# Copies of the transposed probabilities on ScalarE: all at the head of a slot

**Trace summary.** How to read it: one execution, slowest core, us unless ns; L and a number is a source line. 1 busy time by engine, 2 the same in 40 slices (tenths; PEclk the granted TensorE clock), 3 DMA queues, 4 the chain that set the end, 5 groups by cost and what they waited for, 6 DMA issues and landing times.

```text
span 1109.2 us, 25763 instructions
## 1 busy us (share of the span) xinstructions
PE 1062.1 (96%) x9344; PEld 889.2 (80%) x9344; DVE 704.8 (64%) x1718; ACT 817.8 (74%) x2561; POOL 508.2 (46%) x553
## 2 busy tenths in 40 slices
PE   5999999999999899999999999999999999999998
PEld 4787888888788788788888888888877888788776
DVE  7767766666666376766666566765667656655553
ACT  6777877876686486877778777786788757777656
POOL 2444544544553254544545354453545444444433
PEclk9999999999999999999999999999999999999999
DMA  9301000000000000000000000000000000000000
GB/s 245 104 1 43 2 4 2 1 1 7 5 2 7 7 2 5 1 8 7 2 5 2 7 7 1 5 1 13 2 5 2 7 1 2 1 1 2 7 1 14
DMA packets 13555, 15.13 MB, mean 14 GB/s; under 512 B 3252, under 2 KB 11192, under 8 KB 13432
## 3 DMA queue, kind: packets, MB, share of 16 engines
q1 hardware_dynamic: 12776, 11.19, 3.8%
q10 hardware_dynamic: 656, 2.31, 0.6%
HBM read 12.18 MB, written 1.31 MB: 12 GB/s over the span
## 4 chain that ended last, share of the span: by engine, by line
PE 77%; ACT 9%; DVE 8%; issue 5%; POOL 0%; DMA 0%; ACTq 0%; DVEq 0%
PE s_bank L1078 14%; PE t_bank L1094 12%; PE o_bank L1139 12%; PE pa L1030 10%; PE y_bank L1157 7%; ACT prob L570 6%; PE pb L1030 5%; DVE nmax L747 3%; PE pa L1038 3%; PE pb L1225 2%; PE pb L1038 2%; PE o_bank L1129 1%; ACT pT L585 1%; DVE qk_lo L815 1%; PE pa L1237 1%
## 5 line engine op out<-in xcount | busy, mean ns | idle before, releaser
L484 POOL TENSOR_TENSOR prob<-prob,rinv 128x512 f32<-128x512 f32 (+2 forms) x416 | 424.8, 1042 | 544.2 <-DVE rinv L755 544.2
L570 ACT ACTIVATE prob<-s_bank,nmax 128x256 f32<-128x256 f32 (+2 forms) x832 | 382.9, 473 | 200.7 <-DVE nmax L747 199.7
L747 DVE TENSOR_REDUCE nmax<-s_bank 128x2 f32<-128x512 f32 (+2 forms) x416 | 266.8, 683 | 114.4 <-PE s_bank L1078 113.2
L585 ACT ACTIVATE pT<-t_bank 128x512 f32<-128x512 f32 (+1 forms) x416 | 224.4, 601 | 27.2 <-PE t_bank L1094 25.1
L1094 PE MATMUL t_bank<-ident,prob 128*128 128x128 f32 (+2 forms) x1664 | 215.6, 272 | 1.0 <-POOL prob L484 0.8
L1094 PEld LDWEIGHTS t_bank<-ident,prob 128*128 128x128 f32 (+2 forms) x1664 | 185.5, 141 | 8.2 <-issue 3.2
L570 ACT ACTIVATION_READ_ACCUMULATOR prob<-s_bank,nmax 128x1 f32 (+1 forms) x832 | 169.1, 203 | 0.0
L1139 PE MATMUL o_bank<-pT,val_buf 128*64 128x256 f32 x1280 | 156.8, 386 | 1.4 <-ACT pT L585 1.4
L755 DVE RECIPROCAL rinv<-rsum 128x2 f32<-128x2 f32 (+1 forms) x416 | 64.8, 162 | 146.9 <-ACT prob L570 145.4
L815 DVE TENSOR_TENSOR qk_lo<-pa,qk_hi 128x512 fp32r<-128x512 f32 x148 | 102.2, 690 | 37.2 <-ACT qk_hi L597 36.5
L1139 PEld LDWEIGHTS o_bank<-pT,val_buf 128*64 128x64 f32 x1280 | 84.3, 136 | 50.7 <-issue 3.8
(11 more groups left out here) (236 smaller groups left out, 1848.0 us busy)
## 6 DMA issues: line engine op xcount, KB each, us to landing
wo<-in_w_o SPq DMA_DIRECT2D x2, 800.0 KB, 14.2
xs<-in_x SPq DMA_DIRECT2D x8, 160.0 KB, 2.3
second_buf<-in_w_main ACTq DMA_DIRECT2D x2, 640.0 KB, 4.0
out<-o_sb SPq DMA_DIRECT2D x8, 160.0 KB, 1.9
second_buf<-in_w_ctx SPq DMA_DIRECT2D x1, 960.0 KB, 13.7
second_buf<-in_w_rem ACTq DMA_DIRECT2D x2, 480.0 KB, 5.1
ctx_in<-in_ctx SPq DMA_DIRECT2D x8, 96.0 KB, 2.1
wf<-in_w_f SPq DMA_DIRECT2D x1, 400.0 KB
```

Source lines behind the costliest of these rows:

```text
L484: pool.tensor_tensor(p, p, r, ALU.mult).then_inc(sems["norm_ready"], 1)
L570: last = act.activation(prob[0:min(q, P), i % RING, t * k:t * k + k], s_bank[i % 2][0:min(q, P), t * TOK:t * TOK + k], ACT.Exp, bias=nmax[ ...
L585: act.activation(pT[:, i % RINGT, :, 0:width], src, ACT.Copy).then_inc(sems["pT_ready"], 1)
L747: dve.tensor_reduce(nmax[0:q, i % RINGT, :], s_bank[i % 2][0:q, :].rearrange("p (t k) -> p t k", t=2)[:, :, 0:k], AX.X, ALU.max, negate=Tr ...
```

**Starting point.**

| what | value |
|---|---|
| time, median of 3 (lowest, highest) | 1109.07 us (1106.12, 1110.56) |
| the profiled execution: its time, its span | 1111.05 us, 1109.2 us |
| PE busy | 1062.1 us (96%) |
| ACT busy | 817.8 us (74%) |
| DVE busy | 704.8 us (64%) |
| PE busy from 420 to 700 us of the span (280 us) | 276.6 us |
| PE's idle time there, by what ended it | 2.0 us the exponentials, 0.7 us issue, 0.5 us qk_lo |
| ACT's idle time there, ended by the maxima | 52.8 us, 48 times |
| copies into pT (L585) | 416, 224.4 us busy |
| granted TensorE clock, mean | 0.995 of full speed |

**Task.**

```python
def cross_attention(x, ctx, wq, wk, wv, wo, bo):      # 20 heads of 64
    ...
    scores = jnp.einsum('bhnd,bhmd->bhnm', q, k) * SCALE
    attn = jax.nn.softmax(scores, axis=-1)
    out = jnp.einsum('bhnm,bhmd->bhnd', attn, v)
    ...
def block_forward(x, context, ...):
    x = cross_attention(layer_norm(x, g1, be1), layer_norm(x, g1, be1), wq1, wk1, wv1, wo1, bo1) + x
    x = cross_attention(layer_norm(x, g2, be2), context, wq2, wk2, wv2, wo2, bo2) + x
    return geglu_ff(layer_norm(x, g3, be3), w_ff1, b_ff1, w_ff2, b_ff2) + x
...
def _L1_xattn_ref(hidden_states, encoder_hidden_states, ...):
    query = hidden_states @ Wq
    hs = _mha(query, enc @ Wk, enc @ Wv)
    ...
    ca_hs1 = _mha(ca_q1, residual, residual)
    ca_hs2 = _mha(ca_hs1 @ Wq, ca @ Wk_ca, ca @ Wv_ca)
    return (hs + ca_hs2) @ Wout + b_out + residual
```

**Modification.** The word `pt` is taken out of every table of slots. The code that reads it stays, and now always takes the other branch.

```diff
@@ -52,13 +52,13 @@
 
 
 STEADY = [
-    ("self", 0, ["v0+0 qk4+0 low2-2 pt+0", "qk5+0 ff0-2 pt+0", "qk6+0 ff1-2 pt+0", "qk7+0 ff2-2", "qk8+0 ff3-2", "qk9+0 ff4-2",
+    ("self", 0, ["v0+0 qk4+0 low2-2", "qk5+0 ff0-2", "qk6+0 ff1-2", "qk7+0 ff2-2", "qk8+0 ff3-2", "qk9+0 ff4-2",
                  "v2_0-1 blocks-2", "k2_0-1 v2_1-1", "q2_0-1 y2-2", "v2_2-1 x3T-2"]),
     ("ca", -2, ["k2_1-1 final-3 stats0+1", "q2_1-1 cq1T-1 var0+1 sum1+0"]),
-    ("cross", -1, ["q2T-2 v2_3-1 var1+0 pt+0", "q2_2-1 v2p-2 rows0+1 pt+0", "k2_2-1 ln0T+1 res0+1 pt+0", "q2_3-1 cq2-2 low0+1",
-                   "k2_3-1 s2-2 outres-2", "q2_4-1 v2_4-1 s2exp-2", "k2_4-1 v1+1 s2norm-2 rows1+0", "ln1T+0 p2T-2 res1+0 pt+0",
+    ("cross", -1, ["q2T-2 v2_3-1 var1+0", "q2_2-1 v2p-2 rows0+1", "k2_2-1 ln0T+1 res0+1", "q2_3-1 cq2-2 low0+1",
+                   "k2_3-1 s2-2 outres-2", "q2_4-1 v2_4-1 s2exp-2", "k2_4-1 v1+1 s2norm-2 rows1+0", "ln1T+0 p2T-2 res1+0",
                    "qk0+1 c2T-2 low1+0", "qk1+1 c2w-2"]),
-    ("enc", -2, ["ctx+0 v2+1", "qk2+1 qk3+1 sum2-1 var2-1", "v3+1 v4+1 rows2-1 pt+0", "keyT-1 ln2T-1 res2-1"]),
+    ("enc", -2, ["ctx+0 v2+1", "qk2+1 qk3+1 sum2-1 var2-1", "v3+1 v4+1 rows2-1", "keyT-1 ln2T-1 res2-1"]),
 ]
 FIRST = [
     ("self", 0, ["qk2+0 v0+0 wk1+0", "qk3+0 v1+0 res0+0 wk1r+0", "qk4+0 ctx+0 wv1+0 wv1r+0", "qk5+0 - wctx0+0 wv1m+0",
@@ -82,7 +82,7 @@
     ("enc", -2, ["qk1+1 cq1T-1 var2-1", "qk2+1 v1+1 rows2-1", "ln2T-1 cq2-2 res2-1", "keyT-1 v2+1 low2-1"]),
 ]
 FOURTH = [
-    ("self", 0, ["qk3+0 s2-3 s2exp-3 pt+0", "qk4+0 ff0-2 s2norm-3", "qk5+0 ff1-2", "qk6+0 ff2-2", "qk7+0 ff3-2", "qk8+0 ff4-2",
+    ("self", 0, ["qk3+0 s2-3 s2exp-3", "qk4+0 ff0-2 s2norm-3", "qk5+0 ff1-2", "qk6+0 ff2-2", "qk7+0 ff3-2", "qk8+0 ff4-2",
                  "qk9+0 v3+0", "k2_0-1 v4+0", "q2_0-1 y2-2", "p2T-3 x3T-2"]),
     ("none", 0, ["c2T-3 v2_0-1"]),
     ("ca", -2, ["k2_1-1 c2w-3 stats0+1", "q2_1-1 cq1T-1 var0+1 sum1+0"]),
@@ -95,10 +95,10 @@
     ("self", 0, STEADY[0][2]),
     ("ca", -2, STEADY[1][2]),
     ("cross", -1, STEADY[2][2][:6] + ["k2_4-1 - s2norm-2 rows1+0", STEADY[2][2][7], "ctx+0 c2T-2 low1+0", "- c2w-2"]),
-    ("enc", -2, ["k2_0+0 v2_0+0", "q2_0+0 v2_1+0 sum2-1 var2-1", "k2_1+0 v2_2+0 rows2-1 pt+0", "q2_1+0 ln2T-1 res2-1"]),
+    ("enc", -2, ["k2_0+0 v2_0+0", "q2_0+0 v2_1+0 sum2-1 var2-1", "k2_1+0 v2_2+0 rows2-1", "q2_1+0 ln2T-1 res2-1"]),
 ]
 LAST = [
-    ("cross", -1, ["v2_3-1 v2_4-1 low2-2 pt+0", "q2_2-1 ff0-2", "k2_2-1 ff1-2", "q2_3-1 ff2-2", "k2_3-1 ff3-2", "q2_4-1 ff4-2",
+    ("cross", -1, ["v2_3-1 v2_4-1 low2-2", "q2_2-1 ff0-2", "k2_2-1 ff1-2", "q2_3-1 ff2-2", "k2_3-1 ff3-2", "q2_4-1 ff4-2",
                    "k2_4-1 final-3", "qk0+0 keyT-2", "qk1+0 y2-2", "v0+0 x3T-2"]),
     ("self", 0, ["qk2+0 v2p-2", "qk3+0 v1+0 outres-2 sum2-1 var2-1", "qk4+0 blocks-2 rows2-1", "qk5+0 ln2T-1 res2-1", "qk6+0 v2+0 low2-1",
                  "qk7+0 v3+0", "qk8+0 ff0-1", "qk9+0 ff1-1", "v4+0 ff2-1", "ctx+0 ff3-1"]),
```

**Estimate beforehand.** TensorE was taken to bound the steady part. Late values, 6.3 us, about half vanishing, less about 0.5 us for earlier banks, left near 3 us of loss: 1112 us forecast, range 1105 to 1118 us.

**After the run.** The kernel needs nearly the same time, 0.49% more.

| | before | after |
|---|---|---|
| median (lowest, highest), 7 runs each | 1109.07 us (1105.95, 1110.56) | 1114.16 us (1111.54, 1115.7) |
| ratio after / before, 95% interval | | 1.0049 (1.0036 to 1.0061) |
| the profiled execution: its time, its span | 1111.05 us, 1109.2 us | 1111.54 us, 1109.7 us |
| granted clock of the profiled execution | 0.995 | 0.998 |
| PE busy | 1062.1 us | 1059.3 us |

The changed kernel is 5.1 us slower by the medians. The two spans differ by 0.5 us only, because the execution that was profiled before had two more stretches at half the TensorE clock, and the one after was the quickest of its seven.

A forecast was written before the change was run, and what follows sets the result against it.

The forecast's parts named there:

- What bounds the kernel: Steady part: TensorE (PE) sets the pace, busy 276.6 of 280 us; ScalarE waits 52.8 us there for the maxima.
- How many slots really change: Of a period's eight slots losing the word, three keep ScalarE's order; in five, copies into pT and remaining takes swap.
- The ca values: Behind the ca slots two takes go ahead of the copies; the values wait some 0.6 us more, four times.
- The values behind the third self slot: With the gate ahead, the copies end near 598.0 and PE stands some 0.9 us, in three periods.
- The values behind the third cross slot: Later copies into pT were expected to cost about 0.3 us in each of four periods.
- Half of the losses vanish: About half of the 6.3 us should go, because in many slots PE reaches its values after ScalarE finishes.
- the three named places: Values behind the third self, ca and third cross slots: 3 x 0.9 + 4 x 0.6 + 4 x 0.3 = 6.3 us.
- Earlier fill banks gain 0.5 us: Fill banks come free earlier in five slots, but nearly nobody waits for them; about 0.5 us was subtracted.
- The way to the other side: PE reaches no values before the late copies; earlier takes end ScalarE's transpose waits: about 1105 us; over 0.5% faster: 0.08.

**Why the prediction was right, and where it was not.**

The main cause of the slower time is shown: in the slots behind which PE makes the values of a group, ScalarE now does other work ahead of the copies into pT, and PE, which is busy for 99% of the steady part, stands and waits for them. Those places cost 7.6 us when the two traces are compared slot by slot (from the first scores matmul of one slot to that of the next). With the copies put back in those places alone the kernel took 1106.27 us instead of 1114.16, and PE's waits in the values were within 0.1 us of what they had been. The same change also gained 3.6 us elsewhere, so that the traces, with the clock's part taken out, differ by 3.8 us. The medians differ by 5.1 us; about 1 us of that goes with a slightly lower mean clock of the changed kernel's seven executions, which may be chance.

- **What bounds the kernel** (said: PE, not ScalarE's load): right. ScalarE's busy time did not change (817.8 and 817.9 us), and the time moved where PE's waits did.
- **How many slots really change** (said: three of a period's eight keep their order): two do, the first self slot and the third enc slot. In the eighth cross slot two takes stand between the places of the copies. Removing the word there gained: in the period before last PE no longer stood 0.4 us for what one of these takes writes, and the slot behind was 0.48 us shorter.
- **The ca values** (said: 0.6 us in four periods, 2.4 us): the slot grew by 0.71 us in three periods, 2.1 us. In the fourth period slots without units stand between ca and cross, so the word there moved no copies. With the copies ahead of the takes in the first cross slot alone, exactly these three losses went, and the kernel took 1110.93 us.
- **The values behind the third self slot** (said: 0.9 us three times): the slot grew by 0.55 us each time. The step began 0.5 us earlier and then stopped for pT.
- **The values behind the third cross slot** (said: 0.3 us four times): 0.27 us, four times. Right.
- **The places that occur once** were missed. They hold 1.30 + 0.48 + 0.97 = 2.75 us, more than any single place of the steady table. The largest has ScalarE wait 1.07 us for VectorE ahead of a small exponential, with the copies behind it. With these three put back the kernel took 1111.91 us.
- **Half of the losses vanish** (said, because PE often comes late to its values): this step failed. None of the three named places was covered by slack; of the 6.3 us that were named, 3 x 0.71 + 3 x 0.55 + 4 x 0.27 = 4.9 us were lost, where the forecast left 3.1.
- **Earlier fill banks gain 0.5 us** (said, since hardly anyone waits for them): this step failed too, and by the most. The gain was 3.6 us. The largest part, 3 x 0.73 = 2.2 us, did not come through the banks: at the second self slot the gate of the feed-forward had stood behind copies that waited 0.71 us for transposes, VectorE stood 1.83 us for the gate, and the next slot's maxima, exponentials and the scores behind them came late. The other 1.4 us did end at the fills: 3 x 0.31 us where PE no longer stood 0.24 us for a bank that VectorE frees, and 0.48 us for a take of ScalarE's that now goes ahead of the copies. With the word put back in the second self slot and in the four others that make no values step late, the kernel took 1116.31 us, 2.1 us more than with no word at all: the 0.73 and the 0.48 us were lost again, the 0.31 us were not. These five slots were put back together and not one by one.
- **The way to the other side** (said: earlier takes end ScalarE's waits for the transposes and short waits of PE, 1105 us) was part of what happened: ScalarE's idle time ahead of the copies fell from 27.2 to 23.0 us. It was thought of as an alternative to the late values; both came at once. With the copies early only where the values need them, the kernel took 1106.27 us.

That the forecast of 1112 us came near 1114.16 was luck in good part, because its errors had opposite signs: on one side 2.75 us of losses missed and some 3.1 us struck out that were mostly there, on the other 3.1 us of gain not seen and 1.4 us by which the named places came out smaller. The range held; the terms of the sum did not all hold.

**What to carry to other kernels.**

Where one engine works for two readers, the order of its work should be set by the reader that comes first: in this kernel early copies paid in front of the values steps and cost time in other slots, and choosing by slot (the word in 14 slots) gave 1106.27 us against 1109.27 with the word in 31 slots and 1114.16 with it in none. A wait that one instruction meets is passed on to all that stand behind it, so look at what waits behind an instruction that often stands still, also one engine further on. Tables that differ at the ends of a schedule deserve the same look as the steady one: three slots that occur once made 2.75 of 7.6 us here.

**What the runs showed of the hardware.**

The TensorE clock fell to half for single short stretches in the middle of the kernel, and in the six profiled executions only at four places, each in or right behind a stretch in which PE waited. Stretches of the kernel before (bounds, length, then busy us and count of PE, PEld, DVE, ACT, POOL, the granted clock, DMA share, GB/s):

```profile
372.00:375.60 3.60, 2.16 (x18) 1.75 (x17) 2.02 (x9) 3.38 (x12) 2.05 (x3) 1.00 0.00 0
375.60:379.00 3.40, 3.40 (x14) 3.40 (x14) 1.11 (x4) 0.00 (x0) 0.89 (x2) 0.50 0.00 0
```

PE was busy for 2.16 of 3.60 us, standing 1.4 us for qk_lo, and the clock was at half (1.2 GHz) directly after. The slot in which this fell took 1.7 us longer than in the changed kernel's profiled execution, whose clock stayed at full there although PE stood just as long. Whether it falls at such a place is thus a matter of the single execution, and most of the spread of a kernel's times is this: the kernel before took 1107.7 us at a mean clock of 0.998 and 1111.2 us at 0.995. One such place was seen only with late copies. Stretches of the kernel in which the copies ahead of the values steps stay late and the word is back in the other slots of the steady table:

```profile
839.40:842.80 3.40, 2.42 (x20) 1.75 (x18) 2.87 (x9) 3.40 (x12) 2.27 (x3) 1.00 0.02 5
844.40:847.80 3.40, 3.40 (x16) 3.38 (x17) 1.01 (x3) 1.29 (x6) 0.00 (x0) 0.50 0.01 2
```

PE stood 0.88 us for late copies in front of the enc values at 843.3, and the clock fell at 844.4. The profiled execution of the kernel with the word back in the first cross slot has one there too, and in it the clock fell at 839.4, 0.2 us before the values began; those of the kernel before and of the two kernels with early copies in that place have none, and neither has the changed kernel's. The Trainium skill, "TensorE: Matmul & The Clock Gate", section "Part 1: The HAM clock gate", says that the clock is set by how busy PE has lately been; the places agree with that, and six profiled executions are too few to say how often a given wait brings one.
